# First loads on two queues, batch 1 of x turned after the third step, and two work banks exchanged, in a fused mixture-of-experts and adapter kernel

## The chip, the cores and the metric

The kernel runs on one core of one Trainium2 chip. The metric is the device time of one execution in microseconds (us); the profile also gives the span, from the first to the last instruction on the core.

## What is computed

Four residual layers follow each other on `x` (2 batches, 512 tokens, 128 channels, float32), steered by `cond_8` (2 by 8 logits, the same for every token of a batch):

```python
# 0: a shared MLP and the two best of 8 experts, weighted
x = x + sum_e we[:, e] * mlp(x, skill[e]) + mlp(x, shared)   # mlp: (gelu(x @ gate) * (x @ up)) @ down, width 512
# 1: base weight and 8 low-rank adapters of rank 16, mixed by cond_8
x = x + x @ W_base.T + b_base + 2 * sum_e cond_8[:, e] * ((x @ As[e].T) @ Bs[e].T)
# 2: 8 masked matrices, mixed by cond_8
x = x + x @ (sum_g cond_8[:, g] * weight[g] * mask).T + bias
# 3: one expert of 8 (argmax of cond_8), width 256
x = x + (silu(x @ W_up.T + b_up) * (x @ W_gate.T + b_gate)) @ W_down.T + b_down
```

## The kernel before

Channels lie on the 128 partitions. A batch of x is loaded by tokens (`x_tok`), turned on TensorE by four transposes (`turn_x`) into a bank of PSUM (`acc_ps[b]`) and split in two parts, `xT_hi` (ScalarE, `split_x`) and `xT_lo` (VectorE: bank minus the first part). Every product is made of three matmuls of such pairs: high by high, low weight by high x, high weight by low x. Weights are split in the same way: `w_hi` by ScalarE or VectorE, `w_lo` by GpSimd or VectorE.

**The main loop** has 24 steps `n`. A step takes one of six blocks `(weight set s, batch b)` and one quarter `c` of its 512 hidden units: steps 0 to 3 are the shared weights (set 0) on batch 0, 4 to 7 the same on batch 1, then sets 1 to 4 (the two experts of each batch). In a step TensorE makes the gate product (`gate_ps`, one bank) and the up product (one of three banks `up_ps`), then the down product of step `n - 2` (`down`, into `acc_ps[b]`), then a piece of the preparation (`prepare`). ScalarE applies gelu (`gelu_gate`), VectorE multiplies (`hidden`), ScalarE and VectorE split the product (`hid_high`, `hid_low`); ScalarE also splits one expert weight per step from step 2 on, in the order of the sets (`prepare`).

**The preparation** runs in steps 12 to 17 (`PREP` is 12) on two more banks, `work_ps`. It folds layers 1 and 2 into one matrix Q and a column `x3_col` and turns the weights of layer 3: `ST_A` (step 13) leaves a result in each bank, VectorE takes them out as `A2` and `A1T`; `ST_Q` (step 14) writes Q into bank 0; `ST_UGT0` (step 15) and `ST_UGT1` (step 16) turn the layer-3 up and gate weights of batch 0 and 1; `ST_DNT` (step 17) turns the down weights. The tail after the loop is layers 1 to 3.

Each engine runs its instructions in the order in which they are written, and waits at semaphores; there is no scheduler. All loads are issued by the SP queue in a hand-written order: x of batch 0 in two halves, `cond_8` broadcast to 128 partitions (`cond_all`), shared gate, shared up, x of batch 1, shared down. SP then waits for the experts' indices (`top_found`, made on VectorE from `cond_all`), reads them into registers, and issues everything else. TensorE begins with matmuls of zeros (`warm_up`) while it waits for x.

Of the kernel before, what the change touches and what calls it, by code (L numbers as in the profile page):

```python
# [27 lines left out]
def build(nc, x, cond, sk_gate, sk_up, sk_down, sh_gate, sh_up, sh_down, W_base, b_base, As, Bs,  # L28
# [8 lines left out]
    P = 128  # L37
# [29 lines left out]
    with ctx:  # L67
# [78 lines left out]
        x_in = [(sem("x_in0_first"), sem("x_in0_second")), (sem("x_in1"),)]  # L146
        w_in = [[sem(f"w_in{s}_{m}") for m in range(3)] for s in range(SETS)]
# [60 lines left out]
        def _(sp):  # L208
            def load_x(b, lo, hi):
# [60 lines left out]
        def _(pool):  # L270
# [27 lines left out]

            split_weight(0, DOWN)
# [22 lines left out]
        def _(act):  # L322
# [16 lines left out]

            act.wait_ge(scratch_ready, 1)  # L340
# [17 lines left out]
            def leave_work_banks(n):  # L358
# [57 lines left out]
            def gelu_gate(n):  # L416
# [4 lines left out]
                nc.scalar.activation(gelu[:, n % 2, :], gate_ps[:, :], ACT.Gelu_apprx_tanh).then_inc(gelu_ready, 1)  # L421
# [36 lines left out]
        def _(dve):  # L458
# [36 lines left out]

            dve.wait_ge(cond_in, 16)
# [6 lines left out]

            shared_hi(GATE, 0, P)
# [397 lines left out]
```

## Time and profile before

| | us |
|---|---|
| Median of three runs (79.1, 79.29, 80.46) | 79.29 |
| The profiled execution, its own time | 80.06 |
| Span of the profiled execution | 78.3 |
| Around the span (80.06 minus 78.3) | 1.76 |
| TensorE matmul busy | 70.4 (90% of the span) |
| VectorE, ScalarE, GpSimd busy | 52.6, 47.7, 31.1 |

The span is the sum of what TensorE does and of what it waits for at the start, at one place in the middle and in the tail. A busy TensorE is not one at its peak, since matmuls are pipelined: what counts is the distance between the starts of two matmuls, not the duration in a row. Times in rows are counted from the span's start.

### The profile page before, as it was taken

The numbers are of one execution on the slowest core, as the hardware profiler recorded it, in microseconds if no ns is written. First come the engines' busy times: TensorE is split into PE (matmuls) and PEld (weight loads), VectorE is DVE, ScalarE is ACT, GpSimd is POOL, SyncE is SP. The second block draws the span as 40 slices with busy tenths as digits, with TensorE's granted clock in tenths as the row PEclk, the third lists the DMA queues.
The fourth block names the chain that finished last, engine by engine and source line by source line (L and its number), as shares of the span: only waits on it lengthen the run. The fifth ranks groups of instructions, "written<-read, shape, count | busy, mean of one in ns | idle before, by whom it ended". The sixth has DMA issues, their size and how long they took to land.

```text
span 78.3 us, 1111 instructions
## 1 busy us (share of the span) xinstructions
PE 70.4 (90%) x317; PEld 56.1 (72%) x317; DVE 52.6 (67%) x100; ACT 47.7 (61%) x89; POOL 31.1 (40%) x31
## 2 busy tenths in 40 slices
PE   4957999999999999999994899999999999898830
PEld 4516768888888888888881788888888878575720
DVE  0039968699986666664938077699666996938740
ACT  6159387777777777777524168577518966437230
POOL 3000230668976999999995000000000006235100
PEclk9999999999999999999999999999999999999998
DMA  0777298999787930000000000000000000000033
GB/s 12 137 270 255 33 344 135 291 298 320 189 209 219 297 92 4 4 0 0 0 0 0 0 0 0 8 0 0 0 0 0 0 0 0 0 0 0 0 134 134
DMA packets 9621, 6.63 MB, mean 85 GB/s; under 512 B 2832, under 2 KB 8080, under 8 KB 9616
## 3 DMA queue, kind: packets, MB, share of 16 engines
q1 hardware_dynamic: 9472, 6.44, 28.6%
q10 hardware_dynamic: 144, 0.13, 0.5%
q8 instruction: 2, 0.03, 0.2%
q14 instruction: 3, 0.02, 0.1%
HBM read 6.04 MB, written 0.52 MB: 84 GB/s over the span
## 4 chain that ended last, share of the span: by engine, by line
PE 76%; DMA 5%; issue 5%; DVE 3%; ACT 2%; POOLq 2%; POOL 2%; SPq 2%; DVEq 0%
PE gate_ps L691 8%; PE gate_ps L697 7%; PE up_ps L697 7%; PE gate_ps L694 7%; PE up_ps L691 7%; PE up_ps L694 7%; PE acc_ps L715 7%; PE acc_ps L710 7%; PE acc_ps L712 7%; DMA w_raw<-_L_cond_shared_gate_dram 5%; POOLq L67 2%; POOL hid_lo L318 2%; PE work_ps L753 1%; SPq L211 1%; DVE scratch L583 1%
## 5 line engine op out<-in xcount | busy, mean ns | idle before, releaser
L421 ACT ACTIVATE gelu<-gate_ps 128x512 f32<-128x512 f32 x24 | 14.4, 598 | 16.7 <-PE gate_ps L697 16.6
L280 POOL TENSOR_TENSOR w_lo<-w_raw,w_hi 128x512 fp32r<-128x512 f32 x13 | 16.6, 1290 | 13.8 <-DVE w_hi L487 7.8
L620 DVE SCALAR_TENSOR_TENSOR up_ps<-up_ps,w_route,gelu 128x512 f32<-128x512 f32 x16 | 12.1, 759 | 11.9 <-PE up_ps L697 9.9
L563 DVE TENSOR_TENSOR hid_lo<-up_ps,hid_hi 128x512 fp32r<-128x512 f32 x24 | 16.2, 680 | 0.0
L318 POOL TENSOR_TENSOR hid_lo<-scratch,hid_hi 128x512 fp32r<-128x512 f32 x3 | 3.9, 1289 | 26.7 <-DVE hid_hi L589 26.7
L428 ACT ACTIVATE hid_hi<-up_ps 128x512 fp32r<-128x512 f32 x23 | 13.6, 593 | 0.0
L691 PE MATMUL gate_ps<-xT_hi,w_hi 128*128 128x512 f32 x24 | 10.4, 435 | 1.3 <-DVE w_hi L487 1.3
L697 PE MATMUL gate_ps<-xT_lo,w_hi 128*128 128x512 f32 x24 | 9.6, 402 | 0.0
L694 PE MATMUL gate_ps<-xT_hi,w_lo 128*128 128x512 f32 x24 | 9.6, 401 | 0.0
L691 PE MATMUL up_ps<-xT_hi,w_hi 128*128 128x512 f32 x24 | 9.6, 401 | 0.0
L697 PE MATMUL up_ps<-xT_lo,w_hi 128*128 128x512 f32 x24 | 9.6, 400 | 0.0
L694 PE MATMUL up_ps<-xT_hi,w_lo 128*128 128x512 f32 x24 | 9.6, 399 | 0.0
L710 PE MATMUL acc_ps<-hid_hi,w_hi 128*128 128x512 f32 x24 | 9.4, 391 | 0.0
L715 PE MATMUL acc_ps<-hid_lo,w_hi 128*128 128x512 f32 x24 | 9.4, 391 | 0.0
L712 PE MATMUL acc_ps<-hid_hi,w_lo 128*128 128x512 f32 x24 | 9.3, 390 | 0.0
L337 ACT ACTIVATE w_hi<-w_raw 128x512 fp32r<-128x512 f32 x12 | 7.6, 632 | 0.0
L691 PEld LDWEIGHTS gate_ps<-xT_hi,w_hi 128*128 128x128 f32 x24 | 4.6, 193 | 3.0 <-issue 1.9
L615 DVE TENSOR_TENSOR up_ps<-up_ps,gelu 128x512 f32<-128x512 f32 x8 | 5.6, 694 | 1.5 <-PE up_ps L697 1.3
L697 PEld LDWEIGHTS gate_ps<-xT_lo,w_hi 128*128 128x128 f32 x24 | 4.6, 192 | 1.2 <-DVE xT_lo L481 0.3
L694 PEld LDWEIGHTS up_ps<-xT_hi,w_lo 128*128 128x128 f32 x24 | 4.6, 194 | 1.0
L697 PEld LDWEIGHTS up_ps<-xT_lo,w_hi 128*128 128x128 f32 x24 | 4.6, 194 | 1.0
L691 PEld LDWEIGHTS up_ps<-xT_hi,w_hi 128*128 128x128 f32 x24 | 4.7, 194 | 0.9
(141 smaller groups left out, 114.3 us busy)
## 6 DMA issues: line engine op xcount, KB each, us to landing
w_raw<-n_L_cond_skill_gate_dram SPq DMA_DIRECT2D x4, 256.0 KB, 3.8
w_raw<-in_L_cond_skill_up_dram SPq DMA_DIRECT2D x4, 256.0 KB, 4.1
w_raw<-n_L_cond_skill_down_dram SPq DMA_DIRECT2D x4, 256.0 KB, 5.1
mix_w<-in_L_cond_weight_dram SPq DMA_DIRECT2D x1, 512.0 KB, 3.9
x_tok<-in_x_dram SPq DMA_DIRECT2D x2, 128.0 KB, 2.2
w_raw<-_L_cond_shared_gate_dram SPq DMA_DIRECT2D x1, 256.0 KB, 3.7
w_raw<-in_L_cond_shared_up_dram SPq DMA_DIRECT2D x1, 256.0 KB, 3.9
x_tok<-in_x_dram SPq DMA_DIRECT2D x1, 256.0 KB, 4.2
```

The lines of the kernel that those rows point to most:

```text
L280: nc.gpsimd.tensor_tensor(w_lo[:, s, m, :], w_raw[:, s, m, :], f32(w_hi[:, s, m, :]), ALU.subtract).then_inc(w_lo_ready[s][m], 1)
L337: nc.scalar.activation(w_hi[:, s, m, :], w_raw[:, s, m, :], ACT.Copy).then_inc(w_hi_ready[s][m], 1)
L421: nc.scalar.activation(gelu[:, n % 2, :], gate_ps[:, :], ACT.Gelu_apprx_tanh).then_inc(gelu_ready, 1)
L428: nc.scalar.activation(hid_hi[:, n % RING, :], up_ps[n % UPS][:, :], ACT.Copy).then_inc(hid_hi_ready, 1)
L563: nc.vector.tensor_tensor(hid_lo[:, n % RING, :], up_ps[n % UPS][:, :], f32(hid_hi[:, n % RING, :]), ALU.subtract).then_inc(hid_lo_ready, 1)
L620: op = nc.vector.scalar_tensor_tensor(up, up, w_route[:, b, k:k + 1], gelu[:, n % 2, :], ALU.mult, ALU.mult)
L691: nc.tensor.matmul(dst, w[0], xT[0], start=True, stop=False)
L694: nc.tensor.matmul(dst, w[1], xT[0], start=False, stop=False)
L697: nc.tensor.matmul(dst, w[0], xT[1], start=False, stop=True).then_inc(done, 1)
L710: nc.tensor.matmul(acc_ps[b][:, :], w_h, hid_hi[:, n % RING, :], start=False, stop=False, skip_group_check=True)
L712: nc.tensor.matmul(acc_ps[b][:, :], w_l, hid_hi[:, n % RING, :], start=False, stop=False, skip_group_check=True)
L715: nc.tensor.matmul(acc_ps[b][:, :], w_h, hid_lo[:, n % RING, :], start=False, stop=closes, skip_group_check=True).then_inc(down_done, 1)
```

## The change

**The first loads** come from two queues. SP issues the first half of x of batch 0, then the first 128 columns of the shared gate and of the shared up weight, then the remaining 384 columns of each, shared down, and x of batch 1 last. ScalarE's own queue issues the second half of x of batch 0 and `cond_8`, before ScalarE's first activation table is loaded.

**The splits of the shared weights** are dealt out anew: VectorE makes the first gate quarter ahead of the search for the experts' indices; GpSimd makes the first two quarters of the up weight (cast and subtraction); ScalarE's cast of 384 up columns is gone, and VectorE makes the last 256.

**The steps 0 to 2.** Step 0 makes both products' first two matmuls before the two with `xT_lo`. The gate product alternates between `gate_ps` and `work_ps[1]` in steps below 12, so it waits for the gelu of two steps before. Batch 1 of x is turned after the third step (`X_TURN_STEP` is 2) and no longer after the first, on all three engines concerned. Three short matmuls of zeros (128 columns) follow the first four.

**The work banks:** `ST_UGT0` uses bank 1 and waits for `A1T_ready`; `ST_UGT1` uses bank 0 and waits for `x3_col_ready` and `Q_lo_ready`; `ST_DNT` uses bank 1.

The first loads, on SP:

```diff
-            load_x(0, J // 2, J)
-            sp.dma_start(cond_all[:, :, :], cond.rearrange("b e -> (b e)").partition_broadcast(P)).then_inc(cond_in, 16)
-            sp.dma_start(w_raw[:, 0, GATE, :], sh_gate).then_inc(w_in[0][GATE], 16)
-            sp.dma_start(w_raw[:, 0, UP, :], sh_up).then_inc(w_in[0][UP], 16)
-            load_x(1, 0, J)
+            for m, w in ((GATE, sh_gate), (UP, sh_up)):
+                sp.dma_start(w_raw[:, 0, m, 0:P], w[:, 0:P]).then_inc(w_first_in[m], 16)
+            sp.dma_start(w_raw[:, 0, GATE, P:I], sh_gate[:, P:I]).then_inc(w_in[0][GATE], 16)
+            sp.dma_start(w_raw[:, 0, UP, P:I], sh_up[:, P:I]).then_inc(w_in[0][UP], 16)
...
+            load_x(1, 0, J)
```

On GpSimd and ScalarE (the loads, the split of the up weight, the place of `split_x(1)`):

```diff
+            for c in range(2):
+                cols = slice(c * P, (c + 1) * P)
+                pool.wait_ge((w_first_in[UP], w_in[0][UP])[c], 16)
+                nc.gpsimd.tensor_copy(w_hi[:, 0, UP, cols], w_raw[:, 0, UP, cols]).then_inc(w_hi_ready[0][UP], 1)
+                pool.wait_ge(w_hi_ready[0][UP], c + 1)
+                nc.gpsimd.tensor_tensor(w_lo[:, 0, UP, cols], w_raw[:, 0, UP, cols], f32(w_hi[:, 0, UP, cols]),
+                                        ALU.subtract).then_inc(w_lo_ready[0][UP], 1)
...
+            act.dma_start(x_tok[:, 0, J // 2 * P:J * P],
+                          x[0, :, :].rearrange("(p j) d -> p (j d)", j=J)[:, J // 2 * D:J * D]).then_inc(x_in[0][1], 16)
+            act.dma_start(cond_all[:, :, :], cond.rearrange("b e -> (b e)").partition_broadcast(P)).then_inc(cond_in, 16)
...
-            act.wait_ge(w_hi_ready[0][UP], 1)
-            nc.scalar.activation(w_hi[:, 0, UP, P:I], w_raw[:, 0, UP, P:I], ACT.Copy).then_inc(w_hi_ready[0][UP], 1)
...
-                if n == 0:
-                    split_x(1)
                 if n:
...
+                if n == X_TURN_STEP:
+                    split_x(1)
                 prepare(n)
```

On TensorE, the gate bank and the work banks:

```diff
-                    if m == GATE and n:
-                        pe.wait_ge(gelu_ready, n)
+                    if m == GATE and n >= 2:
+                        pe.wait_ge(gelu_ready, gate_free(n))
...
                     if b == 0:
+                        pe.wait_ge(A1T_ready, 1)
+                    else:
                         pe.wait_ge(x3_col_ready, 1)
+                        pe.wait_ge(Q_lo_ready, 1)
                     for k in range(2 * HC):
-                        last = nc.tensor.transpose(work_ps[b][:, k * P:(k + 1) * P], upgate_raw[:, b, k, :], ident[:, :])
+                        last = nc.tensor.transpose(work_ps[1 - b][:, k * P:(k + 1) * P], upgate_raw[:, b, k, :], ident[:, :])
```

The order on TensorE from the first real product to step 1, before (bank names carry their number; a wait in brackets is on the semaphore named):

```order
L691 MATMUL gate_ps<-xT_hi,w_hi 128x512 [waits w_hi_ready0_0,xT_hi_ready]
L694 MATMUL gate_ps<-xT_hi,w_lo 128x512 [waits w_lo_ready0_0]
L697 MATMUL gate_ps<-xT_lo,w_hi 128x512 [waits xT_lo_ready]
L691 MATMUL up_ps0<-xT_hi,w_hi 128x512 [waits w_hi_ready0_1]
L694 MATMUL up_ps0<-xT_hi,w_lo 128x512 [waits w_lo_ready0_1]
L697 MATMUL up_ps0<-xT_lo,w_hi 128x512 [waits xT_lo_ready]
L673 MATMUL acc_ps1<-ident,x_tok 128x128 [waits x_in1]
L673 MATMUL acc_ps1<-ident,x_tok 128x128 x3
L691 MATMUL gate_ps<-xT_hi,w_hi 128x512 [waits w_hi_ready0_0,gelu_ready]
```

and after:

```order
L712 MATMUL gate_ps<-xT_hi,w_hi 128x512 [waits w_hi_ready0_0,xT_hi_ready]
L715 MATMUL gate_ps<-xT_hi,w_lo 128x512 [waits w_lo_ready0_0]
L712 MATMUL up_ps0<-xT_hi,w_hi 128x512 [waits w_hi_ready0_1]
L715 MATMUL up_ps0<-xT_hi,w_lo 128x512 [waits w_lo_ready0_1]
L723 MATMUL gate_ps<-xT_lo,w_hi 128x512 [waits xT_lo_ready]
L723 MATMUL up_ps0<-xT_lo,w_hi 128x512
L712 MATMUL work_ps1<-xT_hi,w_hi 128x512 [waits w_hi_ready0_0]
```

The two matmuls that need `xT_lo` stand last in step 0, step 1 follows at once in another bank, and the transposes of batch 1 are gone from here (they stand after step 2).

VectorE from its start to the first product of a step, before:

```order
L498 MAX top_val<-cond_all 128x8 [waits cond_in]
L498 MAX top_val<-cond_all 128x8
L500 TENSOR_SCALAR neg_max<-top_val 128x2 [waits route_step]
L502 MAX_INDEX top_idx<-top_val,cond_all 128x8 x2
L487 CAST w_hi<-w_raw 128x128 [waits w_in0_0]
L492 TENSOR_TENSOR w_lo<-w_raw,w_hi 128x128 [waits w_hi_ready0_0]
L481 TENSOR_TENSOR xT_lo<-acc_ps0,xT_hi 128x512 [waits xT_hi_ready]
```

and after:

```order
L505 CAST w_hi<-w_raw 128x128 [waits w_first_in_gate]
L512 TENSOR_TENSOR w_lo<-w_raw,w_hi 128x128 [waits w_hi_ready0_0]
L520 MAX top_val<-cond_all 128x8 [waits cond_in]
L520 MAX top_val<-cond_all 128x8
L522 TENSOR_SCALAR neg_max<-top_val 128x2 [waits route_step]
L524 MAX_INDEX top_idx<-top_val,cond_all 128x8 x2
L497 TENSOR_TENSOR xT_lo<-acc_ps0,xT_hi 128x512 [waits xT_hi_ready]
```

The gate quarter moved from behind the search to ahead of it; `xT_lo` still stands behind both.

## Rows read from the trace of the kernel before

**Rows 1.** The page's first line.

```profile
span 78.3 us, 1111 instructions
```

**Rows 2.** Timeline, TensorE, start to step 3: start, duration, engine, line, operation [idle before <-releaser].

```profile
6.26 0.77 PE L691 MATMUL gate_ps<-xT_hi,w_hi 128*128 128x512 f32 x1 [1.25 <-DVE w_hi L487]
6.83 0.63 PE L694 MATMUL gate_ps<-xT_hi,w_lo 128*128 128x512 f32 x1
...
8.97 0.87 PE L673 MATMUL acc_ps<-ident,x_tok 128*128 128x128 f32 x4
...
9.91 0.40 PE L694 MATMUL gate_ps<-xT_hi,w_lo 128*128 128x512 f32 x1
10.14 0.39 PE L697 MATMUL gate_ps<-xT_lo,w_hi 128*128 128x512 f32 x1
...
13.40 0.39 PE L691 MATMUL gate_ps<-xT_hi,w_hi 128*128 128x512 f32 x1
```

**Rows 3.** Timeline, VectorE and TensorE around step 15 (the second stop).

```profile
37.31 0.41 DVE L526 TENSOR_TENSOR A1T<-work_ps,base_sb 128x256 f32<-128x256 f32 x1
...
41.60 0.40 PE L715 MATMUL acc_ps<-hid_lo,w_hi 128*128 128x512 f32 x1
43.30 0.63 PE L753 MATMUL work_ps<-ident,upgate_raw 128*128 128x128 f32 x4 [1.30 <-DVE x_col L533]
43.68 0.48 PE L691 MATMUL gate_ps<-xT_hi,w_hi 128*128 128x512 f32 x1
```

**Rows 4.** Timeline, SP queue: the first DMA issues.

```profile
0.75 0.87 SPq L211 DMA_DIRECT2D x_tok<-in_x_dram  x2
...
1.67 0.42 SPq L216 DMA_DIRECT2D cond_all<-in_cond_dram  x1
```

**Rows 5.** The chain that ended last: start, length, what.

```profile
2.13 3.73 DMA w_raw<-_L_cond_shared_gate_dram
```

**Rows 6.** DMA issues: KB each, median us from issue to landing.

```profile
x_tok<-in_x_dram SPq DMA_DIRECT2D x2, 128.0 KB, 2.2
...
as_sb<-in_L_cond_As_dram SPq DMA_DIRECT2D x1, 64.0 KB, 2.6
...
cond_all<-in_cond_dram SPq DMA_DIRECT2D x1, 8.0 KB, 3.1
```

**Rows 7.** Stretches: busy us of each engine, granted clock, DMA share, GB/s.

```profile
3.00:4.40 1.40, 1.40 (x7) 1.15 (x6) 0.00 (x0) 0.21 (x1) 0.00 (x0) 1.00 0.65 26
4.40:5.40 1.00, 0.61 (x2) 0.00 (x0) 0.54 (x7) 0.49 (x2) 0.00 (x0) 1.00 0.87 326
```

**Rows 8.** Timeline, start-up work of ScalarE, VectorE, and GpSimd's 128-column operations.

```profile
4.19 0.60 ACT L332 ACTIVATE xT_hi<-acc_ps 128x512 fp32r<-128x512 f32 x1 [1.96 <-PE acc_ps L673]
...
5.38 0.16 DVE L502 FIND_INDEX8 top_idx<-top_val,cond_all 128x8 uint32<-128x8 f32 x1
...
6.36 0.68 DVE L481 TENSOR_TENSOR xT_lo<-acc_ps,xT_hi 128x512 fp32r<-128x512 f32 x1
...
9.29 0.70 DVE L615 TENSOR_TENSOR up_ps<-up_ps,gelu 128x512 f32<-128x512 f32 x1
...
19.25 0.77 POOL L305 TENSOR_TENSOR bs_mix<-bs_sb,cond_all 128x128 f32<-128x128 f32 x2
```

**Rows 9.** Instructions on the weights' tiles up to 34 us: ns min/median/max, first and last start, forms.

```profile
L487 DVE CAST w_hi<-w_raw x4: 215/292/421, 5.9 to 8.8; 128x128 fp32r<-128x128 f32 x2, 128x384 fp32r<-128x384 f32 x1, 128x512 fp32r<-128x512 f32 x1
L492 DVE TENSOR_TENSOR w_lo<-w_raw,w_hi x4: 292/422/558, 6.2 to 8.3; 128x128 fp32r<-128x128 f32 x2, 128x384 fp32r<-128x384 f32 x2
```

**Rows 10.** Timeline, first expert load of SP; split of set 2's gate on ScalarE; third down matmul of step 5.

```profile
8.18 0.36 SPq L226 DMA_DIRECT2D w_raw<-n_L_cond_skill_gate_dram  x1
...
19.32 0.63 ACT L337 ACTIVATE w_hi<-w_raw 128x512 fp32r<-128x512 f32 x1
...
23.37 0.39 PE L715 MATMUL acc_ps<-hid_lo,w_hi 128*128 128x512 f32 x1
```

**Rows 11.** DMA issue in 13.30 to 13.45 (set 2's gate), us to landing.

```profile
w_raw<-n_L_cond_skill_gate_dram SPq DMA_DIRECT2D x1, 256.0 KB, 4.8
```

More of the change, by code:

```diff
@@ L186, in f32, with gate_bank, gate_free @@
             return ap.bitcast(F32)
+        def gate_bank(n):
+            return work_ps[1] if n % 2 and n < PREP else gate_ps
+        def gate_free(n):
+            return n - 1 if n <= PREP else n
         def step_parts(n):
@@ L420, in gelu_gate @@
                     act.wait_ge(hid_ready, n - 1)
-                nc.scalar.activation(gelu[:, n % 2, :], gate_ps[:, :], ACT.Gelu_apprx_tanh).then_inc(gelu_ready, 1)
+                nc.scalar.activation(gelu[:, n % 2, :], gate_bank(n)[:, :], ACT.Gelu_apprx_tanh).then_inc(gelu_ready, 1)
             def hid_high(n):
@@ L633, in _ @@
                     hid_low(n - 1)
+                if n == X_TURN_STEP:
+                    split_x(1)
                 prepare(n)
@@ L680, in hidden @@
                 cols = slice(c * P, (c + 1) * P)
-                for m, bank, done in ((GATE, gate_ps, gate_ready), (UP, up_ps[n % UPS], up_ready)):
+                if n == C:
+                    pe.wait_ge(xT_hi_ready, B)
+                banks = ((GATE, gate_bank(n), gate_ready), (UP, up_ps[n % UPS], up_ready))
+                for m, bank, done in banks:
                     dst, w = bank[:, :], (w_hi[:, s, m, cols], w_lo[:, s, m, cols])
-                    parts = 1 if s or c == 0 else 2
-                    if m == GATE and n:
-                        pe.wait_ge(gelu_ready, n)
+                    parts = 1 if s else min(c + 1, 2 if m == GATE else 3)
+                    if m == GATE and n >= 2:
+                        pe.wait_ge(gelu_ready, gate_free(n))
                     if m == UP and n >= UPS:
                         pe.wait_ge(hid_lo_ready, n - UPS + 1)
-                    if c < 2:
+                    if c < 2 or s == 0:
                         pe.wait_ge(w_hi_ready[s][m], parts)
                     nc.tensor.matmul(dst, w[0], xT[0], start=True, stop=False)
-                    if c < 2:
+                    if c < 2 or s == 0:
                         pe.wait_ge(w_lo_ready[s][m], parts)
                     nc.tensor.matmul(dst, w[1], xT[0], start=False, stop=False)
-                    if c == 0 and s == 0:
-                        pe.wait_ge(xT_lo_ready, b + 1)
-                    nc.tensor.matmul(dst, w[0], xT[1], start=False, stop=True).then_inc(done, 1)
+                    if n:
+                        if c == 0 and s == 0:
+                            pe.wait_ge(xT_lo_ready, b + 1)
+                        nc.tensor.matmul(dst, w[0], xT[1], start=False, stop=True).then_inc(done, 1)
+                if n == 0:
+                    pe.wait_ge(xT_lo_ready, 1)
+                    for m, bank, done in banks:
+                        nc.tensor.matmul(bank[:, :], w_hi[:, s, m, cols], xT[1], start=False, stop=True).then_inc(done, 1)
             def down(n):
@@ L840, in turn_out, with warm_up @@
                 last.then_inc(turned, 1)
-            def warm_up(count):
+            def warm_up(count, j=J):
                 for _ in range(count):
-                    nc.tensor.matmul(gate_ps[:, :].rearrange("p (j d) -> p j d", j=J), zeros[:, :],
-                                     zeros[:, :].unsqueeze(1).to_broadcast([P, J, P]), start=True, stop=True)
+                    nc.tensor.matmul(gate_ps[:, 0:j * P].rearrange("p (j d) -> p j d", j=j), zeros[:, :],
+                                     zeros[:, :].unsqueeze(1).to_broadcast([P, j, P]), start=True, stop=True)
             pe.wait_ge(zeros_ready, 1)
             warm_up(WARM_BEFORE_X)
+            warm_up(WARM_FILL, 1)
             pe.wait_ge(ident_ready, 1)
```

35 lines of the change are left out of this document (19 added, 16 removed).

## The prediction, made before the changed kernel had run

> **What bounds the kernel now.** I read the page first: TensorE is 90% busy, its matmuls are pipelined, and it carries three quarters of the chain that ended last. So the time is the distance between starts of matmuls plus TensorE's stops, and I looked for stops in the timeline of TensorE. Outside the tail, which the change leaves alone, there are two of more than half a microsecond. At the start the first real product waits 1.25 us for the first cast of the shared gate weight and begins at 6.26 [rows 2]. In step 15 the transposes of the layer-3 weights wait for `x3_col`, which still lies in the bank that they overwrite [rows 3]. A third loss is the pace. From 6.83 to 8.97 five matmuls start 0.43 us apart, from 9.91 on one every 0.23 [rows 2]: 512 columns in 0.43 us are 1.2 GHz, in 0.23 close to 2.4 GHz. So every matmul ahead of that point costs 0.20 us more than a later one, though the granted clock reads 1.00 in stretches ahead of it too [rows 7]; the pace, not that column, tells the level here. Before the rise TensorE stood idle for 1.25 us and then worked for 2.7 us or more.
>
> From the start of step 3 at 13.40 [rows 2] TensorE is free of stops until step 15. So I predict two things: when step 3 starts, and what step 15 loses.
>
> **When the first product can start.** It needs `xT_hi` and the first gate quarter.
> `xT_hi` ends at 4.19 + 0.60 = 4.79 [rows 8]. The second half of x is now issued beside the first one at 0.75 and not 0.4 later (two issues take 0.87, [rows 4]); at most that is won: 4.4 to 4.8, I take 4.5.
> The gate quarter is issued second on SP, at about 1.2. Before, the whole gate was issued at 2.13 and took 3.73 [rows 5], because it stood behind `cond_all`: from 3.00 to 4.40 the DMA engines were 0.65 busy and moved 26 GB/s, then 326 GB/s [rows 7]. `cond_all` is now in the other queue. Lower bound: the quarter lands like a half of x, 2.2 after its issue [rows 6], at 3.4; `xT_hi` then decides. Upper bound: 5.86 as before. Between them: `cond_all`, issued 0.4 earlier than 1.67 [rows 4] and 3.1 long [rows 6], lands near 4.35, and the quarter shares the engines with it until then; another 64 KB load took 2.6 under load [rows 6], which gives 3.8. I take 4.5, nearest to the end of `cond_all`, since the stretch until 4.40 shows engines that are held and not idle. The cast of 128 columns takes 0.22 [rows 9]: the first product starts at **4.8** (4.5 to 6.0).
>
> **Whether step 0 and 1 then flow.** At the slow pace the first matmul takes 0.57 (6.26 to 6.83), the next ones 0.43 [rows 2].
> The low gate part is due at 5.37; VectorE has it at 4.75 + 0.29 [rows 9] = 5.05.
> The up part is due at 5.8 (high) and 6.2 (low). It lands just behind the gate quarter, near 4.7, and GpSimd casts it. No row shows a cast on GpSimd; it lies between nothing and its two-input operation of the same size, 0.77 / 2 = 0.39 [rows 8]. With 0.39 each: 5.1 and 5.5, in time.
> `xT_lo` is now due only at 4.8 + 0.57 + 3 x 0.43 = 6.66. VectorE does the search first: before, from the landing of `cond_all` at 1.67 + 3.1 = 4.77 [rows 4, 6] to 5.54 [rows 8], 0.77. So 5.05 + 0.77 + 0.68 [rows 8] = 6.5. In time by 0.15.
> Step 1 is due at 7.5: cast and subtraction of 384 columns (at most 0.42 and 0.56, [rows 9]) end at 7.5 for the low part, which is due 0.4 later. Its gate goes to a bank that no gelu has to free.
> The rest of VectorE's splits (256 columns twice and the 512 cast, at most 0.42 each) end near 8.7. Then two products at 0.70 and `hid_lo` at 0.68 [rows 8] end at 10.8, and the matmul that needs it is due at 11.2 (below). Hidden, with 0.4 to spare.
> ScalarE's two DMA issues delay its first table load by some 0.9 us; that ends before `xT_hi` is wanted, and costs nothing.
>
> **The pace.** Before, it rose some 2.85 us after the first product (between 2.7 and 3.6, [rows 2]). If it does so again, it rises at 7.65: 0.57 and then (7.65 - 5.37) / 0.43 = 5.3, so 6.3 slow matmuls. The other 11.7 of the 18 in steps 0 to 2 take 0.23 each, 2.7, until 10.35. The transposes of batch 1, now here, take 0.38 with what follows them [rows 3], say 0.45; three down matmuls 0.69. Step 3 starts at **11.45** and not at 13.40: **1.95 us** won. The three short warm-up matmuls lie in the wait for x and cost nothing.
>
> **Step 15.** The transposes start 1.70 after the last down matmul (41.60 to 43.30, [rows 3]); a matmul follows the one ahead 0.23 later when nothing waits. In bank 1 they need `A1T`, ready at 37.72 [rows 3], four microseconds early. So **1.47 us** goes. What is late next: batch 1's transposes now wait for `x3_col` and `Q_lo`, but stand one step later, more than 2 us, and by then VectorE is done. The down weights' wait for `upgateT_lo` moves along with its producers.
>
> **What may be given back.** ScalarE splits set 2's gate in step 5, at 19.32 [rows 10]; it was issued near 13.37 and landed at 18.2 [rows 11]. With step 3 1.95 earlier ScalarE asks for it at 17.4. But the search ends at 5.8 and not 5.54, so SP's first expert load (8.18, [rows 10]) and all behind it come some 0.25 later, not earlier: 18.4. ScalarE stands for 1.0, and the gelu of step 6 and `hid_hi` of step 5 are queued behind. TensorE needs `hid_lo` of step 5 at 23.37 - 1.95 = 21.4 [rows 10]: 18.4 + 0.63 (split) + 0.60 (gelu) + 0.70 + 0.68 = 21.0. Hidden by 0.4; each microsecond of stop beyond 1.4 costs TensorE one.
>
> **The sum.** 1.95 + 1.47 = 3.42. Against the profiled execution, 78.3 in the span [rows 1] and 80.06 in all, that is 76.64. Its time stands 0.77 above the median of the runs, 79.29; from the median it is 75.87. Three covers above are only 0.15 to 0.4 wide, thinner than what they rest on; I give 0.2 for them and say **76.1**, with 75.5 to 76.8 as this case's own range. What a measurement can tell from no change is about 2%, 1.6 us.
>
> **Rivals.**
> *The second queue brings the weights no earlier.* Both queues feed the same engines, and `cond_all` held them until 4.40 whoever waited [rows 7]. Then only an issue slot is won: start at 6.26 - 0.43 = 5.83, the pace rises at the same time as before, 9.1: 7.3 slow matmuls, 10.7 x 0.23 = 2.5, step 3 at 12.7, 0.7 won. With step 15: **77.1**. For it: the held engines; against it: the quarter is no longer behind `cond_all` in one queue. The Trainium skill speaks for it: by "DMA: Bandwidth & Descriptors", Issuing engines are not separate DMA queues, loads issued from several engines interleave on the same 16 DMA engines and save only the time to issue them. Its section Queues, rings and completion order adds that an engine takes turns between its queues packet by packet, which would make the quarter land about when `cond_all` does, as I took above. No row of this trace has two queues loading at once. Chance 0.2.
> *More is won.* TensorE no longer idles before the first product, so the pace may rise right away, and the quarter may land at its lower bound: start at 4.45. Then VectorE decides: search from 4.35 to 5.1, `xT_lo` to 5.8, splits to 8.0, two products and `hid_lo` to 10.1, step 3 at 10.35, 3.05 won. ScalarE's stop grows to 1.9 and gives back 0.5. 79.29 - 2.55 - 1.47 = **75.3**. Chance 0.15.
> *The stop of step 15 only moves.* VectorE's queue there is 0.68 of `hid_lo` and 0.4 of `Q_lo` behind the product; if TensorE runs into it one step later, half returns: 76.1 + 0.75 = **76.9**. Against it: step 16's products ask for results of step 13. Chance 0.07.
> *Slower: GpSimd's first cast is late.* Step 0 now has its up weight from an engine that did no cast before. Each microsecond after 5.8 is TensorE's. From 9.2 on the whole gain is gone; a pause of 5.7 us ahead of the cast (end at 10.8) makes the kernel 2% slower: **80.9**. Against it: its other operations show no such pause. By the Trainium skill, "GPSIMD Engine Reference", Instruction dispatch, the first call of a freshly loaded kernel costs about 6 us, which would give 81.2; no row here shows one. Chance 0.03.
>
> **How the numbers follow.** Forecast 0.55, the rivals 0.2, 0.15, 0.07, 0.03. Limit of "faster" is 77.7: the forecast, "more" and "moves" lie below it; of the first rival, with what else may be lost there, three quarters. That is some 0.9, less a little for what I don't see: faster 0.87, same 0.10, slower 0.03. The range takes in "more" with 0.3 below it and the first rival with 0.7 above: 75.0 to 77.8.
>
> **What would show it.** In the changed profile: first product near 4.8, and which row released it; `cond_all` and the quarter's landing; the start of the pace of 0.23; step 3 near 11.45; no wait for `x3_col` ahead of the first layer-3 transposes; ScalarE waiting for a DMA in step 5. I am wrong if TensorE waits for GpSimd's part or for `xT_lo` in step 0, or if it stops behind ScalarE in step 7.

## The result, and the profile after

| | median, us | runs | profiled execution, us | its span, us |
|---|---|---|---|---|
| before | 79.78 | 79.1 to 80.46 | 80.06 | 78.3 |
| changed | 76.75 | 76.22 to 76.94 | 76.58 | 74.8 |

The changed kernel is faster: 0.9638 of the time before, with a 95% interval of 0.9523 to 0.9752. Executions of the kernel before lie in two groups, near 79.0 us (6 of 30 in all) and near 80.4 us (24), and its profile shows one of the second, so what the change wins depends on which of them it is measured against. By the medians it wins 3.03 us here, against 79.1 and 79.29 alone 2.45.

The first line of the page of the changed kernel answers to [rows 1]:

```profile
span 74.8 us, 1130 instructions
```

The timeline of TensorE in the changed kernel, at the start [rows 2] and around step 15 [rows 3] (start, duration, engine, line, operation):

```profile
5.30 0.80 PE L712 MATMUL gate_ps<-xT_hi,w_hi 128*128 128x512 f32 x1
5.89 0.63 PE L715 MATMUL gate_ps<-xT_hi,w_lo 128*128 128x512 f32 x1
6.32 0.63 PE L712 MATMUL up_ps<-xT_hi,w_hi 128*128 128x512 f32 x1
6.75 0.45 PE L715 MATMUL up_ps<-xT_hi,w_lo 128*128 128x512 f32 x1
7.04 0.40 PE L723 MATMUL gate_ps<-xT_lo,w_hi 128*128 128x512 f32 x1
7.27 0.40 PE L723 MATMUL up_ps<-xT_lo,w_hi 128*128 128x512 f32 x1
...
11.39 0.39 PE L712 MATMUL work_ps<-xT_hi,w_hi 128*128 128x512 f32 x1
...
39.60 0.40 PE L741 MATMUL acc_ps<-hid_lo,w_hi 128*128 128x512 f32 x1
39.83 0.60 PE L782 MATMUL work_ps<-ident,upgate_raw 128*128 128x128 f32 x4
```

Read the distances of starts. The first product begins at 5.30 instead of 6.26, without an idle stretch ahead of it. Three matmuls stand 0.43 to 0.59 ahead of the next, then the distance falls to 0.29 and 0.23 (1.2 GHz, then close to 2.4). Step 3 begins at 11.39 instead of 13.40, 2.01 earlier. The layer-3 transposes start 0.23 after the last down matmul, where it was 1.70: 1.47 gone. 2.01 + 1.47 = 3.48, and the spans differ by 78.3 - 74.8 = 3.5. Nothing else moved the end.

The rest of the start-up in the same kernel's timeline, of ScalarE, VectorE, GpSimd and SP; it answers to [rows 8, 10]:

```profile
4.65 0.60 ACT L348 ACTIVATE xT_hi<-acc_ps 128x512 fp32r<-128x512 f32 x1 [1.48 <-PE acc_ps L691]
...
17.34 0.63 ACT L353 ACTIVATE w_hi<-w_raw 128x512 fp32r<-128x512 f32 x1
...
3.76 0.23 DVE L505 CAST w_hi<-w_raw 128x128 fp32r<-128x128 f32 x1 [2.75 <-DMA w_raw<-_L_cond_shared_gate_dram]
...
4.78 0.16 DVE L524 FIND_INDEX8 top_idx<-top_val,cond_all 128x8 uint32<-128x8 f32 x1
...
4.61 0.29 POOL L311 CAST w_hi<-w_raw 128x128 fp32r<-128x128 f32 x1 [3.13 <-DMA w_raw<-in_L_cond_shared_up_dram]
...
7.57 0.35 SPq L235 DMA_DIRECT2D w_raw<-n_L_cond_skill_gate_dram  x1
```

The DMA issues of its first 2.5 us (queue, KB each, us from issue to landing) answer to [rows 5, 6]:

```profile
x_tok<-in_x_dram SPq DMA_DIRECT2D x1, 128.0 KB, 2.6
x_tok<-in_x_dram ACTq DMA_DIRECT2D x1, 128.0 KB, 2.8
w_raw<-_L_cond_shared_gate_dram SPq DMA_DIRECT2D x1, 64.0 KB, 2.5
...
cond_all<-in_cond_dram ACTq DMA_DIRECT2D x1, 8.0 KB, 2.7
```

The halves of x are issued at 0.75 and 0.76 and land at 3.35 and 3.56; the gate quarter is there at 1.20 + 2.5 = 3.7 and `cond_all` at 1.19 + 2.7 = 3.9. What released the first product is `xT_hi`, which ends at 5.25; the gate quarter had been cast 1.26 us before. The indices are found at 4.94.

### The profile page after: what moved, and what is told of

It reads as the page before. It is cut to its first block, busy times and chain, and to the rows that moved or that the text cites. A ratio compares the mean times of both kernels' runs of the same rounds, so it can differ in the third digit from the quotient of the medians.

```text
span 74.8 us, 1130 instructions
## 1 busy us (share of the span) xinstructions
PE 69.5 (93%) x320; PEld 56.8 (76%) x320; DVE 52.5 (70%) x99; ACT 47.2 (63%) x88; POOL 32.9 (44%) x35
## 4 chain that ended last, share of the span: by engine, by line
PE 85%; issue 3%; ACT 2%; DVE 2%; POOLq 2%; POOL 2%; DVEq 0%
PE up_ps L712 8%; PE acc_ps L736 7%; PE acc_ps L741 7%; PE acc_ps L738 7%; PE up_ps L715 7%; PE up_ps L719 7%; PE gate_ps L712 6%; PE gate_ps L715 6%; PE gate_ps L719 5%; PE gate_ps L875 5%; PE acc_ps L691 2%; PE work_ps L719 2%; PE work_ps L715 2%; PE work_ps L712 2%; POOLq L68 2%
## 5 line engine op out<-in xcount | busy, mean ns | idle before, releaser
L437 ACT ACTIVATE gelu<-gate_ps 128x512 f32<-128x512 f32 x18 | 10.8, 598 | 12.7 <-PE gate_ps L719 12.4
L719 PE MATMUL up_ps<-xT_lo,w_hi 128*128 128x512 f32 x23 | 9.0, 390 | 0.0
L712 PE MATMUL gate_ps<-xT_hi,w_hi 128*128 128x512 f32 x18 | 7.9, 441 | 0.0
L715 PE MATMUL gate_ps<-xT_hi,w_lo 128*128 128x512 f32 x18 | 7.3, 404 | 0.0
L719 PE MATMUL gate_ps<-xT_lo,w_hi 128*128 128x512 f32 x17 | 6.7, 391 | 0.0
L741 PEld LDWEIGHTS acc_ps<-hid_lo,w_hi 128*128 128x128 f32 x24 | 4.5, 188 | 1.1 <-DVE hid_lo L581 0.2
L738 PEld LDWEIGHTS acc_ps<-hid_hi,w_lo 128*128 128x128 f32 x24 | 4.5, 188 | 0.9
L736 PEld LDWEIGHTS acc_ps<-hid_hi,w_hi 128*128 128x128 f32 x24 | 4.5, 188 | 0.9
```

What stands on the lines that cost most here:

```text
L437: nc.scalar.activation(gelu[:, n % 2, :], gate_bank(n)[:, :], ACT.Gelu_apprx_tanh).then_inc(gelu_ready, 1)
L712: nc.tensor.matmul(dst, w[0], xT[0], start=True, stop=False)
L715: nc.tensor.matmul(dst, w[1], xT[0], start=False, stop=False)
L719: nc.tensor.matmul(dst, w[0], xT[1], start=False, stop=True).then_inc(done, 1)
L736: nc.tensor.matmul(acc_ps[b][:, :], w_h, hid_hi[:, n % RING, :], start=False, stop=False, skip_group_check=True)
L738: nc.tensor.matmul(acc_ps[b][:, :], w_l, hid_hi[:, n % RING, :], start=False, stop=False, skip_group_check=True)
```

## The experiments

All use the changed kernel (A) or the kernel before (B) with the edits named. They ran on three chips, with B on each (medians 80.57, 80.37 and 80.44) and A again on the third alone, so the places in the traces say more than a comparison of times across chips. The table reads four places in each trace. "Fast from" is the start of the first matmul from which the next follows within 0.25 us, which I take for the rise of the pace; in the two kernels B with three more zeros the next one waits for `xT_lo`, and there it is the second matmul, which is as short (0.43 and 0.42) as fast ones are. "Stops" is what TensorE lost in step 15 and, in the one-queue kernel, in step 7. The last column is the span less step 3's start and the stops.

| kernel | median (runs), us | first product | fast from | step 3 | stops | span | rest |
|---|---|---|---|---|---|---|---|
| B | 79.78 (79.1 to 80.46) | 6.26 | 9.91 | 13.40 | 1.47 | 78.3 | 63.4 |
| A | 76.75 (76.22 to 76.94) | 5.30 | 7.04 | 11.39 | 0 | 74.8 | 63.4 |
| B, banks exchanged | 79.04 (77.57 to 79.2) | 6.39 | 10.65 | 13.91 | 0 | 77.3 | 63.4 |
| A, old banks | 77.88 (77.71 to 78.42) | 5.38 | 7.59 | 11.72 | 1.47 | 76.6 | 63.4 |
| A, one queue | 76.84 (76.6 to 77.24) | 5.23 | 5.67 | 11.35 | 0.75 | 75.5 | 63.4 |
| A, no zeros behind x | 78.42 (77.67 to 78.57) | 5.31 | 11.29 | 13.35 | 0 | 76.8 | 63.4 |
| B, three more zeros | 79.01 (78.93 to 79.17) | 6.51 | 6.82 | 12.53 | 1.47 | 77.4 | 63.4 |
| A, batch 1 turned after step 0 | 77.08 (76.71 to 77.22) | 5.42 | 5.75 | 11.51 | 0 | 74.9 | 63.4 |
| A, one gate bank | 77.26 (77.15 to 77.36) | 5.37 | 5.71 | 12.03 | 0 | 75.4 | 63.4 |
| A, x on SP | 76.91 (76.65 to 77.14) | 5.57 | 7.75 | 11.88 | 0 | 75.3 | 63.4 |
| B, banks and three more zeros | 77.62 (77.41 to 77.82) | 6.14 | 6.45 | 12.21 | 0 | 75.6 | 63.4 |
| A again | 76.32 (75.98 to 76.5) | 5.35 | 6.31 | 11.15 | 0 | 74.6 | 63.4 |
| A, no fill ahead of x | 76.6 (76.14 to 77.89) | 5.45 | 7.75 | 11.88 | 0 | 75.3 | 63.4 |

In the row of the one-queue kernel the stop is found by this difference, and the trace below locates it. In every other row the rest comes out at 63.4 by itself. So the start of step 3 and the stops hold the whole effect, as the prediction supposed, and the question is what sets the start of step 3. The last kernel below, with set 2's loads early, is not in the table.

**The banks alone, and all but the banks.** The first kernel is B with the exchange of banks, the second A without it:

```diff
                     if b == 0:
+                        pe.wait_ge(A1T_ready, 1)
+                    else:
                         pe.wait_ge(x3_col_ready, 1)
+                        pe.wait_ge(Q_lo_ready, 1)
...
-                        last = nc.tensor.transpose(work_ps[b][:, k * P:(k + 1) * P], upgate_raw[:, b, k, :], ident[:, :])
+                        last = nc.tensor.transpose(work_ps[1 - b][:, k * P:(k + 1) * P], upgate_raw[:, b, k, :], ident[:, :])
```

> The kernel before with the exchange of the work banks alone. Theory: the stop ahead of the layer-3 transposes in step 15 goes whole and comes back nowhere, 1.47 us: ratio near 0.982, span near 76.8, last down matmul to first transpose 0.23 us. Rival (the stop only moves): TensorE stops again in step 16 or 17 and half or more comes back, 0.0 to 0.75 us won. The start is the start of before: first product near 6.26, step 3 near 13.4, and it is a second look at where the pace of 0.23 begins there.

> The changed kernel with the work banks as they were. Theory: the two halves of the change add up, so this loses 1.47 us against the changed kernel (near 78.2) and keeps 2.0 us against the kernel before; the stop stands again ahead of the layer-3 transposes. Rival (the halves depend on each other, since the earlier start already moves VectorE's work away from the stop): less than 0.7 us is lost. The start repeats that of the changed kernel: first product near 5.3, the pace of 0.23 from near 6.8, step 3 near 11.4.

Step 15 in the timeline of B with the banks exchanged:

```profile
42.12 0.40 PE L715 MATMUL acc_ps<-hid_lo,w_hi 128*128 128x512 f32 x1
42.35 0.60 PE L756 MATMUL work_ps<-ident,upgate_raw 128*128 128x128 f32 x4
```

and in that of A with the old banks:

```profile
39.92 0.40 PE L741 MATMUL acc_ps<-hid_lo,w_hi 128*128 128x512 f32 x1
41.62 0.63 PE L779 MATMUL work_ps<-ident,upgate_raw 128*128 128x128 f32 x4 [1.30 <-DVE x_col L551]
```

The stop goes with the banks and comes back with them, 1.70 against 0.23 apart, whichever start the kernel has. On the same chip B took 80.57, so the exchange alone is worth 1.53 by the medians and 1.47 by the trace. Step 16 shows no stop in its place (the transposes there start 0.23 after the last down matmul as well).

**The first loads from one queue.** The second half of x and `cond_8` go back to SP, ahead of the weight quarters; the quarters and the dealing of the splits stay:

```diff
             load_x(0, 0, J // 2)
+            load_x(0, J // 2, J)
+            sp.dma_start(cond_all[:, :, :], cond.rearrange("b e -> (b e)").partition_broadcast(P)).then_inc(cond_in, 16)
             for m, w in ((GATE, sh_gate), (UP, sh_up)):
...
-            act.dma_start(x_tok[:, 0, J // 2 * P:J * P],
-                          x[0, :, :].rearrange("(p j) d -> p (j d)", j=J)[:, J // 2 * D:J * D]).then_inc(x_in[0][1], 16)
-            act.dma_start(cond_all[:, :, :], cond.rearrange("b e -> (b e)").partition_broadcast(P)).then_inc(cond_in, 16)
```

> The changed kernel with the second half of x and cond issued by SP again, right behind the first half of x, ahead of the quarters. Theory (the second queue pays through cond, which no longer stands ahead of the quarters, while x itself lands later with it): x lands at 2.95 and 3.40 as before and xT_hi ends near 4.8 and not 5.25, but the gate quarter lands only near 5.1, the first product starts near 5.4 to 5.5, VectorE's search ends near 6.3 and not 4.94, xT_lo near 7.0 stops TensorE in step 0: step 3 is 0.5 to 1.0 us later, 0.5 to 1.0 us lost. Rival (both queues feed the same engines, only issue slots are won): less than 0.3 us lost.

The first loads of this kernel, its transposes of x on TensorE, and VectorE's first cast and the start of the search:

```profile
x_tok<-in_x_dram SPq DMA_DIRECT2D x2, 128.0 KB, 2.3
w_raw<-_L_cond_shared_gate_dram SPq DMA_DIRECT2D x1, 64.0 KB, 2.4
cond_all<-in_cond_dram SPq DMA_DIRECT2D x1, 8.0 KB, 2.6
...
3.47 1.07 PE L690 MATMUL acc_ps<-ident,x_tok 128*128 128x128 f32 x4
...
4.57 0.23 DVE L504 CAST w_hi<-w_raw 128x128 fp32r<-128x128 f32 x1 [3.55 <-DMA w_raw<-_L_cond_shared_gate_dram]
...
5.17 0.22 DVE L519 MAX8 top_val<-cond_all 128x8 f32<-128x8 f32 x2
```

ScalarE and TensorE around the split of set 2's gate, and SP's issue of it:

```profile
19.40 0.63 ACT L355 ACTIVATE w_hi<-w_raw 128x512 fp32r<-128x512 f32 x1 [1.97 <-DMA w_raw<-n_L_cond_skill_gate_dram]
...
20.67 0.39 PE L718 MATMUL up_ps<-xT_lo,w_hi 128*128 128x512 f32 x1
21.05 0.50 PE L735 MATMUL acc_ps<-hid_hi,w_hi 128*128 128x512 f32 x1
21.39 0.40 PE L737 MATMUL acc_ps<-hid_hi,w_lo 128*128 128x512 f32 x1
21.89 0.50 PE L740 MATMUL acc_ps<-hid_lo,w_hi 128*128 128x512 f32 x1
...
14.07 0.34 SPq L237 DMA_DIRECT2D w_raw<-n_L_cond_skill_gate_dram  x1
```

The first product does not come later (5.23): the gate quarter is cast at 4.57 to 4.80, still ahead of `xT_hi`. Nor does it come earlier, though x does. The first half lands at 0.75 + 2.3 = 3.05, and in B the transposes start 0.12 behind its landing (2.95 and 3.07); here they start at 3.47, when the short matmuls of zeros are through. By this the zeros hold `xT_hi` back by some 0.3, which is an estimate, as no run has one queue without them. What suffers is the search. `cond_all` lands at 1.67 + 2.6 = 4.27, but the search stands behind the gate quarter on VectorE, and the quarter lands at 2.13 + 2.4 = 4.53 instead of 3.7. So the search ends at 5.93 and not at 4.94, SP's first expert load goes out at 8.58 and not at 7.57, and set 2's gate at 14.07 and not at 12.77. ScalarE then stands 1.97 for it, and TensorE loses 0.15 and 0.27 ahead of the down matmuls of step 5 (0.38 and 0.50 where 0.23 is usual), with 0.11 and 0.11 more at the first matmuls behind the pauses: some 0.65, near the 0.75 of the table. The time is that of A within what these runs tell, since here the pace rose at 5.67. Of the theory the late search came true; its wait did not stop TensorE in step 0 but in step 7.

**x and the up quarter change queues.** x of batch 0 stays on SP, and the up quarter goes on ScalarE's queue ahead of `cond_8`:

```diff
             load_x(0, 0, J // 2)
-            for m, w in ((GATE, sh_gate), (UP, sh_up)):
-                sp.dma_start(w_raw[:, 0, m, 0:P], w[:, 0:P]).then_inc(w_first_in[m], 16)
+            load_x(0, J // 2, J)
+            sp.dma_start(w_raw[:, 0, GATE, 0:P], sh_gate[:, 0:P]).then_inc(w_first_in[GATE], 16)
...
-            act.dma_start(x_tok[:, 0, J // 2 * P:J * P],
-                          x[0, :, :].rearrange("(p j) d -> p (j d)", j=J)[:, J // 2 * D:J * D]).then_inc(x_in[0][1], 16)
+            act.dma_start(w_raw[:, 0, UP, 0:P], sh_up[:, 0:P]).then_inc(w_first_in[UP], 16)
```

> The changed kernel with the second half of x back on SP behind the first one, and the first quarter of the up weight in its place on ScalarE's queue; cond stays there. Theory (the first product waits for xT_hi, which came later than in the kernel before, at 5.25 and not 4.79, because the two halves of x share the DMA engines): x lands by 3.45, xT_hi ends near 4.95, the first product starts near 5.0, 0.2 to 0.4 us won against the changed kernel, cond and the experts' indices as early as there. Rival (the sum of what the engines must move ahead of x decides, not the queue): xT_hi near 5.25 again, no difference.

It brings nothing. Two rows of the timeline of TensorE:

```profile
3.47 1.42 PE L690 MATMUL acc_ps<-ident,x_tok 128*128 128x128 f32 x4
...
5.57 0.79 PE L711 MATMUL gate_ps<-xT_hi,w_hi 128*128 128x512 f32 x1
```

The transposes are spread over 1.42 instead of 1.09 us, since the second half of x now comes last (the halves take 2.4 and 3.0 from issue to landing, so the second lands at 4.2), and the first product starts at 5.57. In all the traces here a half of x took 2.1 to 2.4 us when SP's queue alone issued the first loads, and 2.4 to 3.0 when ScalarE's queue issued loads beside it.

**The matmuls of zeros.** Four kernels. A without any behind the first four (`WARM_FILL` 3 to 0 and `WARM_AFTER_X` 2 to 0), A without the three short ones alone (`WARM_FILL` 3 to 0), B with five behind x instead of two, and B with those and the exchanged banks:

```diff
-    WARM_BEFORE_X, WARM_AFTER_X = 4, 2
+    WARM_BEFORE_X, WARM_AFTER_X = 4, 5
```

> The changed kernel without the three short warm-up matmuls and without the two behind the transposes: TensorE stands idle for some 0.6 us ahead of x and 0.7 us or more ahead of the first product. Theory (the pace rose 1.5 us after the first product and not 2.85 because TensorE no longer stood idle before it): the pace of 0.23 begins later, 2.5 us or more after the first product, three to six more matmuls cost 0.2 each, 0.5 to 1.2 us lost. Rival (the moment of the rise has nothing to do with that idle time): the pace rises as in the changed kernel, within 0.3 us lost.

> The kernel before with five matmuls of zeros behind the first transposes in place of two, so that TensorE no longer stands idle ahead of the first product at 6.26. Theory (the idle time ahead of the first product keeps the pace low, and a good part of the changed kernel's gain at the start is this and not the earlier first product): the pace of 0.23 begins within 1.5 us of the first product, step 3 starts near 12.2 and not 13.4 to 13.9, 1.0 to 1.7 us won with no load moved. Rival (only the earlier loads count): less than 0.4 us won.

> The kernel before with the exchange of the work banks and the five matmuls of zeros behind the first transposes, no load and no split moved. Theory (the two are most of the gain: 1.5 us of the banks and 1.0 to 1.4 us of the pace): 2.5 to 2.9 us won, which leaves 0.3 to 0.9 us to everything else in the change. Rival (the first loads and the new order of the steps 0 to 2 carry at least half): 2.0 us won or less.

> The changed kernel without the three short matmuls of zeros. Theory (x lands at 3.35, and the short ones end about there, so they cost TensorE 0.1 us at most): the transposes start within 0.1 us of 3.5, times within 0.3 us. Rival (they hold the transposes back): transposes start near 3.1, 0.3 us or more won. If the short idle time that this opens ahead of the transposes already keeps the pace low, 0.5 us or more is lost.

Timeline of TensorE in A without zeros behind the first four:

```profile
5.31 0.79 PE L712 MATMUL gate_ps<-xT_hi,w_hi 128*128 128x512 f32 x1 [0.69 <-ACT xT_hi L348]
...
10.59 0.63 PE L712 MATMUL gate_ps<-xT_hi,w_hi 128*128 128x512 f32 x1
11.02 0.43 PE L715 MATMUL gate_ps<-xT_hi,w_lo 128*128 128x512 f32 x1
11.29 0.40 PE L719 MATMUL gate_ps<-xT_lo,w_hi 128*128 128x512 f32 x1
```

and in B with both edits:

```profile
6.14 0.47 PE L691 MATMUL gate_ps<-xT_hi,w_hi 128*128 128x512 f32 x1 [0.65 <-DVE w_hi L487]
6.45 0.42 PE L694 MATMUL gate_ps<-xT_hi,w_lo 128*128 128x512 f32 x1
6.98 0.50 PE L697 MATMUL gate_ps<-xT_lo,w_hi 128*128 128x512 f32 x1
...
12.21 0.39 PE L691 MATMUL gate_ps<-xT_hi,w_hi 128*128 128x512 f32 x1
```

and in A again, which is A without an edit:

```profile
5.35 0.79 PE L712 MATMUL gate_ps<-xT_hi,w_hi 128*128 128x512 f32 x1
5.94 0.54 PE L715 MATMUL gate_ps<-xT_hi,w_lo 128*128 128x512 f32 x1
6.31 0.40 PE L712 MATMUL up_ps<-xT_hi,w_hi 128*128 128x512 f32 x1
...
11.15 0.39 PE L712 MATMUL work_ps<-xT_hi,w_hi 128*128 128x512 f32 x1
```

A without zeros loses no time ahead of its first product, which starts at 5.31 as in A, but thirteen matmuls run at the slow pace, and step 3 comes 1.96 later, more than the 0.5 to 1.2 that the theory gave. Its times, 77.67 to 78.57, lie above all of A's, 75.98 to 76.94, though on another chip. B with both edits starts late, but at once at the fast pace.

With no load moved, the banks and three matmuls of zeros bring B from 80.44 to 77.62 by the medians on one chip, 2.82 of the 4.12 that A brought there. But three of B's twelve executions there took 78.93 to 78.97. Against those the ratio is 0.9836 (0.9807 to 0.9865), which is 1.3 us, no more than the exchange of the banks brings, and A brings 2.65. With the zeros alone it is the same: 79.01 where B took 80.37 by the median, and 78.92 in its quickest execution. So the zeros don't make B's quickest executions quicker; they make every execution like them. The ten executions with the zeros lie close together in each kernel (78.93 to 79.17 and 77.41 to 77.82), and only 6 of B's 30 are that quick.

That in these six the pace rises early without the zeros is not shown, for none of them has a trace. It fits: with 77.15 in the span and the rest as in the table, step 3 would start at 77.15 - 63.4 - 1.47 = 12.28 (an estimate), and with the zeros it starts at 12.53 and 12.21. A on the same chip starts it at 11.15, so 1.06 us is left to the first loads, the splits and the order of the steps. How much of the gain they carry thus depends on what it is measured against: against B's median the theory holds, that banks and pace are most of the gain; against B's quick executions its rival does, that the loads and the order carry half of it.

The three short matmuls alone are not settled. Without them TensorE idled 0.54 ahead of the transposes, and the pace rose 2.3 behind the first product instead of 1.0. That cost 0.7 in this execution (step 3 at 11.88 and 11.15), but the runs, 76.14 to 77.89, lie across those of A, 75.98 to 76.5, and with all the zeros in place the pace rose 2.2 behind the first product in two other kernels (A with old banks, and with x on SP).

**The place of the turn.**

```diff
-    X_TURN_STEP = 2
+    X_TURN_STEP = 0
```

> The changed kernel with batch 1 of x turned behind the first step again, on all three engines. Theory (the place of the turn is neutral for TensorE as long as x of batch 1 has landed, at 7.46): the transposes come at 7.5, VectorE's 0.68 for xT_lo of batch 1 now stands between two products and makes hid_lo of step 0 end at its due time: 0 to 0.4 us lost. Rival (the late turn is what lets the steps 0 to 2 flow): TensorE waits for x of batch 1 or for hid_lo, 0.7 us or more lost.

The timeline of TensorE between steps 0 and 1:

```profile
7.55 0.66 PE L691 MATMUL acc_ps<-ident,x_tok 128*128 128x128 f32 x4 [0.47 <-DMA x_tok<-in_x_dram]
```

x of batch 1 is now loaded last and lands at about 7.5, so transposes after step 0 stand 0.47 for it, a little more than the 0.4 of the theory. The pace rose at once here, which hid the loss in the sum.

**One gate bank.**

```diff
-            return work_ps[1] if n % 2 and n < PREP else gate_ps
+            return gate_ps
```

> The changed kernel with one bank for the gate product, so that step 1 waits for the gelu of step 0. Theory: with the pace already high in step 1, the gate matmul of step 1, due at 7.5, waits for a gelu that ends at 8.1, and the one of step 2 waits again: 0.6 to 1.0 us lost. Rival (the alternating bank is not needed, since VectorE's chain to hid_lo of step 0 is nearly as late): less than 0.3 us lost.

The timeline of TensorE at the start of steps 1 and 2:

```profile
6.64 0.40 PE L723 MATMUL up_ps<-xT_lo,w_hi 128*128 128x512 f32 x1
7.74 0.50 PE L712 MATMUL gate_ps<-xT_hi,w_hi 128*128 128x512 f32 x1 [0.70 <-ACT gelu L437]
...
9.00 0.40 PE L719 MATMUL up_ps<-xT_lo,w_hi 128*128 128x512 f32 x1
9.39 0.50 PE L712 MATMUL gate_ps<-xT_hi,w_hi 128*128 128x512 f32 x1
```

Step 1 must wait for the gelu of step 0: 1.10 between starts where 0.23 is usual, and 0.39 ahead of step 2. So an early start at the fast pace is worth a microsecond less without the alternating bank.

**The changed kernel again, and set 2's loads early.** The last kernel is the one with one queue, with `load_expert(2, ...)` moved directly behind `load_expert(1, ...)`, to take away the wait in step 5:

```diff
             load_expert(1, first[0])
+            load_expert(2, second[0])
...
-            load_expert(2, second[0])
```

> The changed kernel once more, beside the others of this call. 3.0 us won against the kernel before, as in the first result. TensorE has no idle time ahead of its first product, so the pace of 0.23 begins 0 to 2 us after it, not 2.85 or more.

> The kernel with one queue for the first loads, and on SP the loads of expert set 2 directly behind those of set 1, ahead of the small loads of layers 1 and 2. Theory (the one queue lost time not at the start but in step 5, where ScalarE waited 1.97 us for set 2's gate and TensorE 0.7 us behind it): ScalarE waits for no load, TensorE has no stop between step 3 and step 15, 0.6 to 0.8 us less than with one queue alone, at or below the time of the changed kernel. Rival (the 0.7 us has another cause, as the late indices on VectorE): it stays.

A took 76.32, with a ratio of 0.966 (0.9611 to 0.971). The other took 77.63, with runs from 76.4 to 80.88, and a profiled execution of 80.19; its ratio of 0.9745 (0.9601 to 0.989) doesn't tell it from A. In its timeline the split of set 2's gate doesn't wait any more, but that of set 3's gate does, and TensorE stops behind it:

```profile
26.84 0.63 ACT L355 ACTIVATE w_hi<-w_raw 128x512 fp32r<-128x512 f32 x1 [3.41 <-DMA w_raw<-n_L_cond_skill_gate_dram]
...
28.59 0.47 PE L735 MATMUL acc_ps<-hid_hi,w_hi 128*128 128x512 f32 x1 [1.52 <-ACT hid_hi L443]
...
13.37 2.41 SPq L266 DMA_DIRECT2D base_sb<-in_L_cond_W_base_dram  x1
...
24.05 0.33 SPq L237 DMA_DIRECT2D w_raw<-n_L_cond_skill_gate_dram  x1
```

Ahead of set 3's gate stand the same loads as with one queue alone, where it was issued at 21.80. It goes out 2.25 later because two of SP's issues took 2.41 and 1.35 us here, and 0.58 and 0.38 there; why they did stays open. So the theory's wait went, and another came in the one execution that has a trace. No kernel here beats A beyond doubt.

## Why the prediction was right, and which of its steps were not

The forecast of 76.1 us and the measured 76.75 differ by 0.65, and the range of 75.0 to 77.8 holds every run of the changed kernel. The two sums it was made of came out: step 3 at 11.39 where 11.45 was said (its terms add up to 11.48), and 1.47 in step 15. But the first of them is right through two errors that cancel, which is luck: the first product came 0.50 late, and the eighteen matmuls of steps 0 to 2 took 4.96 (5.30 to 10.26) instead of 5.55.

- **The first product** was put at 4.8 and came at 5.30: the term of `xT_hi`. I let the second half of x gain from its earlier issue and took 4.5 for `xT_hi`, from bounds of 4.4 and 4.8. It ended at 5.25, outside both. The two halves and the gate quarter load at the same time and delay each other, 2.6 and 2.8 us from issue to landing where the median was 2.2 [rows 6]; against 2.95 and 3.40 before (0.75 and 1.2, plus 2.2), x came 0.40 and 0.16 later. I had applied this to the weights, in a rival, but not to x. The four transposes take 1.09 from the first on in both kernels (they start at 3.07 and 3.52), so it is the first half that decides, and I had counted on the second. The Trainium skill, "DMA: Bandwidth & Descriptors", Issuing engines are not separate DMA queues, has loads from several engines interleave on the same 16 DMA engines and save only the time of issuing; the trace agrees, with 0.4 us saved at the issue and 0.16 lost at the landing.
- **The gate quarter** was put at 4.5 and landed at 3.7, near the lower bound of 3.4. I took the end of the stretch in which `cond_all` holds the engines [rows 7]; in the other queue it did not hold the quarter back, and itself landed at 3.9. Even right behind `cond_all` in one queue the quarter took only 2.4 from issue to landing, with the engines at 117 GB/s from 3.00 to 4.40, so that the whole gate took 3.73 before [rows 5] can't be put down to `cond_all` alone, as I did; the whole gate is four times the bytes. As `xT_hi` decides, this changed nothing.
- **The pace** was to rise 2.85 after the first product, as before, with 6.3 slow matmuls (3.65 before, when read as in the table). It rose 1.74 after it in A and 0.96 after it in A again, behind three and two slow matmuls. This is the term that paid for the late first product: the half of the rival "more is won" that I gave 0.15 with its other parts. A without the zeros shows that it hangs on what TensorE does ahead of the first product: with the same first product at 5.31, taking the zeros away moved the rise from 7.04 to 11.29 and step 3 by 1.96. Length of idleness alone doesn't order the cases: 0.69 ahead of the first product went with a rise 6.0 later in one kernel, 0.65 and 0.71 with a rise at once in two others, whose TensorE had worked without a pause from 1.06 to 5.49 and 5.80. Nor does the work ahead settle it: behind the same zeros as in A the rise came 0.33 to 2.21 after the first product in eight traces, and what sets it within that span stays open.
- **The short zeros** "cost nothing": in A they cost next to nothing (its transposes start 0.17 behind the landing of x, 0.12 in B), but I gave them no benefit either. The zeros behind the first four together hold 1.96 us in the traces; the three short ones' own part stays open. With one queue, where x lands earlier, they stand in its way.
- **VectorE's order.** The search was to end at 5.8 and ended at 4.94, so expert loads went out 0.61 earlier than before (7.57 against 8.18) instead of 0.25 later.
- **The give-back**, a wait of 1.0 in step 5, hidden, did not occur: set 2's gate, issued at 12.77 with 4.5 to land, was there at 17.27, and ScalarE took it at 17.34. The mechanism itself showed in the one-queue kernel, where the search ended at 5.93, close to my 5.8. ScalarE stood 1.97; 1.97 - 1.4 of cover gives 0.57 lost on TensorE, and 0.65 to 0.75 was lost.
- **Step 15** is right in mechanism and size, and the two bank experiments show it.
- **The rival that the second queue brings nothing** is half borne out: with one queue the first product comes no later and the time is the same. Its price of 77.1 was wrong, since it gave no gain to loading a quarter first, which is what makes the weight early in either form: 5.86 for the whole gate before, 4.53 for the quarter with one queue, 3.7 with two. The second queue's own part is the last 0.8 of these, and through the order on VectorE, which splits the quarter ahead of the search, the search and the wait for set 2's gate.
- **The slower rival**, GpSimd's first cast: 0.29 us, done at 4.90, and the second 0.35. The pause of about 6 us that the Trainium skill, "GPSIMD Engine Reference", Instruction dispatch, names for the first call of a freshly loaded kernel appears in no run here; the first cast took 0.29 in every one.
- **The turn and the alternating gate bank**, to which I gave no price of their own, are what lets steps 0 to 2 flow: undone one by one, they bring stops of 0.47, and of 0.87 and 0.16 (1.10 and 0.39 less the usual 0.23).

The sum is one against the profile of before: 80.06 - 3.42 = 76.64, and the profile after took 76.58. From the median of 79.29 it gave 75.87, and the measured median is 0.88 above that, of which the 0.2 for the unseen covers little. The executions near 79.29 were quicker before the change already, so not all of the 3.42 was there to be won from them; if their step 3 started near 12.3, as estimated above, the pace is the part they had. That the forecast lies between the two, and so near the result, is luck as well.

How much of the 0.96 at the first product and the 1.05 behind it (13.40 - 6.26 against 11.39 - 5.30) belongs to each edit is not fully settled: the moment of the rise differs between executions of one kernel (7.04 and 6.31 in A), and one profiled execution of each kernel is what there is.

## What to carry to other kernels

Split the span at a point behind which nothing differs, and check with a few kernels that the rest stays the same; then each experiment needs only one number, here the start of step 3. Fill TensorE's wait for the first operands with work when the slow pace of its first matmuls is on the path, let that work end when the operand lands, and judge it from distances of starts, never from the first product's time alone. A second issuing queue didn't make x faster here: load a small first piece of the weight, and look on each engine for what stands ahead of the work that decides a long chain later (here the search for the experts' indices). Whether x loaded with nothing beside it would pay has no run here.

## What was not expected of the hardware

- At the same first product, 5.30 and 5.31, the first steps took 6.09 or 8.04 us by what TensorE had done before, while the granted clock reads 1.00 over the start in both traces; there the level shows only in the distances (0.43 and 0.23 us for 512 columns). In the kernel with set 2's loads early it does read 0.50 from 31.00 to 33.00, where the matmuls stand 0.43 apart again, 2 us behind the stop of 1.52.
- `cond_8`, 8 KB broadcast to 128 partitions, took as long as a load of 64 KB or more, from either queue: 3.1 us ahead of the whole gate [rows 6], 2.6 ahead of a quarter in the same queue, 2.7 and 3.2 from the second queue in A and in the kernel with x on SP.
- A cast of 128 columns took 0.29 us on GpSimd and 0.23 on VectorE, closer than the 0.39 that I took as the upper bound.
